# Four-head results scaled by reciprocal rows after the value product, GpSimd makes the normalised channels, projection chain a slot later

## The chip, the cores and the metric

One core of one Trainium2 chip runs the whole kernel. The metric is the device time of one launch in microseconds, lower is better. One core has TensorE (PE in the profile, its weight loads PEld), VectorE (DVE), ScalarE (ACT), GpSimd (POOL) and SyncE (SP), which issues all DMAs of this kernel. Each engine runs its own instructions in order; semaphores tie them together.

## What is computed

Sixteen images of 256 channels and 32 x 32 points pass through two layers. The first is attention with four heads of 64 channels and a residual, the second a group norm with eight groups, attention with one head over all 256 channels, a projection and a residual.

```python
# layer 0, x: (B, C, H, W), xt: (B, H*W, C)
qkv = xt @ Wp.T + bp                      # per head: 64 q, 64 k, 64 v
attn = softmax(einsum('bihd,bjhd->bijh', q, k) * 64 ** -0.5, axis=2)
res = einsum('bijh,bjhd->bihd', attn, v).reshape(B, -1, 256)
x = (res @ Wo.T + bo + xt)                # back to (B, C, H, W)
# layer 1
h = group_norm(x, norm_w, norm_b)         # 8 groups, eps 1e-5
q, k, v = split(einsum('oc,bchw->bohw', qkv_w, h))
attn = softmax(einsum('bnc,bcm->bnm', q, k) * 256 ** -0.5)
out = einsum('bnm,bmc->bnc', attn, v)
return x + einsum('oc,bchw->bohw', proj_w, out) + proj_b
```

## The kernel before

**Tiles and units.** A unit is one half (512 rows) of one head's attention: `("H", h, c)` is head `h`, half `c` of the first layer, `("L", 0, c)` of the second, written H21, L01 and so on below. A unit has four tiles of 128 rows by 1024 columns. A tile goes through five steps: TensorE makes its scores in one of two PSUM buffers `ring`; VectorE takes the negative row maximum; ScalarE writes the exponentials into `probs` and their row sums into `den`; GpSimd multiplies the tile by the reciprocal of its sums; TensorE transposes it in eight 128 x 128 blocks into two buffers `tbank` (`transposes`, L611), four blocks in each. ScalarE evicts each block row as an upper half and VectorE as a lower half (`pt_hi`, `pt_lo`), because every product is made of two- or three-term splits of the float32 values. Two slots later TensorE multiplies them with the values into `acc`; when a unit's four tiles are in, ScalarE and VectorE bring the 64 x 512 result into `o_f`, with the bias added there.

**Slots.** `SCHEDULE` (L72) is an order written out by hand. A stage is a row of slots, in each of which one tile is transposed. In a slot TensorE does, in this order: the values of the tile two slots back, a group product (`stat`), the slot's transposes, a filler product into `ring` (`fill`), and the scores of the tile six slots ahead. The first stage (`PRO`) prepares image 0, `BODY` runs fifteen times and finishes one image while it prepares the next, `LAST` finishes the last image. The 40 slots of `BODY` hold H21 in 0 to 3, H30, H31, H00, H01, H10, H11, then H20 in 28 to 31 (first scored in slot 22), L01 in 32 to 35, L00 in 36 to 39. The first three units are the rest of image n, the five after them belong to image n+1, and L01, L00 are the second layer of image n.

**Names in the schedule.** K0, K1, Q0, Q1, Va, Vb are the fillers that project image n+1 for head pairs 0 and 1; W0, W1 the output projection of the first layer, two halves of the channels; g0, g1 and va, vb the products of the second layer from the normalised channels. The `do` column lists tasks of the other engines: O0, O1a, O1b split the attention results of heads 0 and 1, of head 2 and 3's first half, and of their second half into `og_hi` (ScalarE) and `og_lo` (GpSimd), which W0 and W1 read; VS brings one head's values to their place (ScalarE's upper, VectorE's lower half); s0, s1 are ScalarE's sums of squares for the group norm; G1 and G2 are TensorE's tiny products that average the sums over a group (L597); between G2 and the channels GpSimd makes the affine factors `ga`, `gb` (L1021). m0, m1 make the normalised channels (VectorE, L930) in `o_f` and `x_stage`, h0, h1 split them into `chan_hi` (ScalarE) and `chan_lo` (GpSimd, L1032) for g0 and g1. y0, y1 split the next image's channels.

**Copies of K and Q.** The scores of a head pair need K's halves on other partitions: `duplicate_k` (L391) issues six copies on SP's queue once K's lower half is written, the last two only when the first four have landed; `stack_q` (L402) does three for Q. The score of a head of pair 1 (`scores`, L493 to L502) waits for `k_dup[1]` and `q_moved[1]`.

**Releases around the change.** The first transposes of a unit wait for the normalising of its last tile (L617):

```python
                if it == 0:

                    pe.wait_ge(norm_done, at.of_tile("norm_done", (u, IT - 1, 0)))
```

Of the kernel before, what the change touches and what calls it, by code (L numbers as in the profile page):

```python
# [62 lines left out]
def tiles_of(units, gen):  # L63
# [11 lines left out]
        {},  # L75
# [5 lines left out]
    LAST: (0, (12, 14),  # L81
        {14: "W0", 15: "W1", 18: "g0", 19: "g1", 20: "va", 22: "vb"},
        {16: "G1", 17: "G2"},
        {10: ["O1a"], 13: ["O1b"], 16: ["s0", "s1"], 17: ["m0", "m1", "h0", "h1"]}),
# [59 lines left out]
def norm_tiles(kind, s, late):  # L144

    if late:
        return [t for t in softmax_tiles(kind, s) if t[1] == IT - 1]
    if s == 0:
        return [] if kind == PRO else [(*t, 0) for t in NEXT_TILES[-2:]]
    return [t for t in softmax_tiles(kind, s - 1) if t[1] != IT - 1]  # L150
# [27 lines left out]
def tasks(kind, names):  # L178
# [13 lines left out]
    "norm_done": order_of(norm_order),  # L192
    "hi_done": order_of(lambda k: done_fills(k, NO_HI)),
# [15 lines left out]
class At:  # L209
# [35 lines left out]

    def ring_buffer(self, key):
        first = 0 if self.kind == PRO else len(ORDER["ring_full"][PRO])
        return (first + ORDER["ring_full"][self.kind].index(key)) % 2


def build_program(nc, x, Wp, bp, Wo, bo, norm_w, norm_b, qkv_w, proj_w, proj_b, out):
# [4 lines left out]
    with ctx:  # L256
# [37 lines left out]
        ident = sb("ident", [P, P])  # L294
# [5 lines left out]
        rden = sb("rden", [P, 2 * IT])  # L300
        csum = sb("csum", [P, CC])
# [9 lines left out]
        raw_wp = probs[:, 0:2, :].rearrange("p a (b c) -> p (a b) c", c=C)  # L311
        raw_wo = probs[:, 2, 0:2 * C].rearrange("p (a c) -> p a c", c=C)
        raw_pj = probs[:, 2, 2 * C:4 * C].rearrange("p (a c) -> p a c", c=C)
        raw_l1 = probs[:, 3:5, :].rearrange("p a (b c) -> p (a b) c", c=C)
        pj_t = probs[:, 5, 0:2 * C].rearrange("p (a c) -> p a c", c=C)

# [7 lines left out]
        norm_done = S["norm_done"]  # L324
# [5 lines left out]
        chain = sem("chain")  # L330
# [10 lines left out]
        def buf(unit, it):  # L341
            return unit[2] * IT + it

# [36 lines left out]
        def sp_part(sp, kind, n):  # L380
# [56 lines left out]
            if kind == LAST:  # L437
                load_residual(B - 1)
            else:
                duplicate_k(0)  # L440
                stack_q(0)
                if kind == BODY:
                    load_residual(n)
                stack_q(1)
                duplicate_k(1)
            if kind != LAST and not final_pass(kind, n):

                image = 1 if kind == PRO else n + 2
                if kind == PRO:
                    sp.wait_ge(q_moved[1], Q_COPIES * 16)  # L450
                else:
                    sp.wait_ge(split_lo, at.of("split_lo", "h1"))
                load_x(image, 0)
                sp.wait_ge(split_lo, at.of("split_lo", "y0"))
                load_x(image, 1)
            if kind != PRO:
                image = n if kind == BODY else B - 1
                for u in L1_UNITS:
                    sp.wait_ge(acc_done, at.of("acc_done", u))
                    cols = slice(u[2] * HALF, u[2] * HALF + HALF)  # L460
                    for cc in range(CC):
                        sp.dma_start(out_t[image, cc, :, cols], resid[:, cc, cols]).then_inc(stored, 16)
            if kind == LAST:
# [3 lines left out]
        def pe_part(pe, kind, n):  # L467
# [67 lines left out]
            def filler(name):  # L535
                dst = take_ring(name)
                if name in ("w0", "w1"):

                    if name == "w0":
                        pe.wait_ge(wp_loaded, 6 * 16)  # L540
                        pe.wait_ge(const_made, 5)
                    cc = int(name[1])
                    for t in range(6):
                        last = nc.tensor.transpose(dst[:, t * P:(t + 1) * P], raw_wp[:, t, cc * P:(cc + 1) * P], ident[:, :])
                elif name in ("w2", "w3"):
# [3 lines left out]
                    raw = raw_wo if name == "w2" else raw_pj  # L549
# [562 lines left out]
```

## Time and profile before

| | |
|---|---|
| median of 3 runs | 2882.38 us (2874.47, 2882.38, 2882.45) |
| profiled execution, its own time | 2880.54 us |
| its span in the trace | 2878.4 us |
| mean granted TensorE clock | 0.989 |
| busy: TensorE / VectorE / ScalarE / GpSimd | 95% / 70% / 63% / 51% |

The span is the time between the first and the last instruction in the trace of one execution; its own time, measured around it, is 2.1 us longer. TensorE is busy nearly everywhere, so the views to read are those that show where it is not: its waits by what ended them, and its instructions in order of time around such a wait. Busy shares of the other engines are averages over all slots and say little of a single one.

### The profile page before, as it was taken

To read this page: it belongs to the slowest core of one execution; us is meant where nothing else is said; L and a number is where in the kernel's file an instruction comes from. 1 tells how busy PE (TensorE), PEld (TensorE's weight loads), DVE (VectorE), ACT (ScalarE), POOL (GpSimd) and SP (SyncE) were. 2 spreads that over 40 slices of the span, in tenths; PEclk is the share of its full clock that TensorE was granted. 3 is DMA by queue.
4 is the path that set the end of the run, shared out by engine and by line. 5 is a ranking of instruction groups with operands and counts; after the bars stand their busy time and mean duration, and the time that the engine had idled before them with its cause. 6 is when DMAs were issued, how large, how long until landed. Compare 5 with 4: busy or idle time off the path is not lost.

```text
span 2878.4 us, 41175 instructions
## 1 busy us (share of the span) xinstructions
PE 2739.9 (95%) x15460; PEld 2269.5 (79%) x15460; DVE 2011.6 (70%) x3128; ACT 1811.6 (63%) x3147; POOL 1463.0 (51%) x825
## 2 busy tenths in 40 slices
PE   6899999999999999999999999999999999999978
PEld 4678878788787888878787787887878888787867
DVE  3786776767667586776867768676676866758653
ACT  3775765756667575665757657566675756657553
POOL 2654545545455454554545445454554545545442
PEclk8999999999999999999999999999999999999999
DMA  3220212102121021211202122021210212112000
GB/s 93 50 56 23 63 41 69 42 15 56 41 70 41 23 58 32 70 41 38 59 22 63 41 61 50 15 56 41 70 41 16 56 41 70 41 31 59 15 30 15
DMA packets 45814, 130.59 MB, mean 45 GB/s; under 512 B 8752, under 2 KB 10800, under 8 KB 45616
## 3 DMA queue, kind: packets, MB, share of 16 engines
q1 hardware_dynamic: 45616, 127.96, 17.3%
q8 instruction: 123, 2.02, 0.3%
q14 instruction: 75, 0.61, 0.1%
HBM read 35.66 MB, written 16.78 MB: 18 GB/s over the span
## 4 chain that ended last, share of the span: by engine, by line
PE 74%; DVE 10%; ACT 4%; DMA 4%; POOL 4%; issue 2%; SPq 1%; DVEq 0%; ACTq 0%
PE ring L474 41%; PE acc L474 13%; PE tbank L622 11%; PE acc L656 5%; PE acc L654 5%; DVE pt_lo L851 4%; POOL probs L1012 4%; DMA q_st<-o_f 2%; DVE negmax L954 2%; DMA k_ll<-k_ll 2%; DVE k_ll L854 1%; ACT k_hh L693 1%; ACT pt_hi L693 1%; SPq L389 1%; DVE o_f L941 1%
## 5 line engine op out<-in xcount | busy, mean ns | idle before, releaser
L1012 POOL TENSOR_TENSOR probs<-probs,rden 128x1024 f32<-128x1024 f32 x640 | 1214.1, 1905 | 1200.0 <-DVE rden L960 1200.0
L693 ACT ACTIVATE pt_hi<-tbank 128x512 fp32r<-128x512 f32 x1280 | 698.0, 596 | 565.6 <-PE tbank L622 556.1
L851 DVE TENSOR_TENSOR pt_lo<-tbank,pt_hi 128x512 fp32r<-128x512 f32 x1280 | 820.3, 682 | 259.6 <-ACT pt_hi L693 254.9
L954 DVE TENSOR_REDUCE negmax<-ring 128x1 f32<-128x1024 f32 x640 | 777.7, 1215 | 147.8 <-PE ring L474 145.2
L701 ACT ACTIVATE probs<-ring,negmax 128x1024 f32<-128x1024 f32 x640 | 717.6, 1121 | 142.7 <-DVE negmax L954 138.2
L622 PEld LDWEIGHTS tbank<-ident_word,probs_word 128*128 128x128 f32 x5120 | 505.0, 140 | 183.6 <-DVE pt_lo L851 84.2
L622 PE MATMUL tbank<-ident_word,probs_word 128*128 128x128 f32 x5120 | 539.0, 245 | 60.7 <-DVE pt_lo L851 46.3
L474 PE MATMUL ring<-k_hh,q_st 128*128 128x512 f32 x1024 | 432.6, 422 | 15.0 <-DMA q_st<-o_f 8.7
L474 PE MATMUL ring<-k_ll,q_st 128*128 128x512 f32 x1024 | 403.4, 394 | 0.0
L656 PE MATMUL acc<-pt_lo,v_st 128*128 128x512 f32 x1024 | 401.6, 392 | 0.0
L654 PE MATMUL acc<-pt_hi,v_st 128*128 128x512 f32 x1024 | 400.9, 392 | 0.0
L474 PEld LDWEIGHTS ring<-k_hh,q_st 128*128 128x128 f32 x1024 | 192.6, 188 | 58.5 <-issue 10.1
L654 PEld LDWEIGHTS acc<-pt_hi,v_st 128*128 128x128 f32 x1024 | 192.8, 188 | 42.6
L656 PEld LDWEIGHTS acc<-pt_lo,v_st 128*128 128x128 f32 x1024 | 192.7, 188 | 42.0 <-DVE pt_lo L851 0.2
L474 PEld LDWEIGHTS ring<-k_ll,q_st 128*128 128x128 f32 x1024 | 193.6, 189 | 27.3
L474 PE MATMUL ring<-chan_hi,og_hi 128*128 128x512 f32 x512 | 208.3, 407 | 0.0
L474 PE MATMUL acc<-pt_hi,v_hi 128*128 128x512 f32 x512 | 203.0, 396 | 0.9 <-DVE resid L947 0.9
L474 PE MATMUL ring<-chan_lo,og_hi 128*128 128x512 f32 x512 | 200.6, 392 | 0.0
L474 PE MATMUL ring<-chan_hi,og_lo 128*128 128x512 f32 x512 | 200.3, 391 | 0.0
L474 PE MATMUL acc<-pt_hi,v_lo 128*128 128x512 f32 x512 | 200.0, 391 | 0.0
L474 PE MATMUL acc<-pt_lo,v_hi 128*128 128x512 f32 x512 | 158.4, 391 | 0.0
L815 ACT ACTIVATE o_f<-acc 64x512 f32<-64x512 f32 x128 | 76.1, 594 | 106.8 <-PE acc L656 103.3
(105 smaller groups left out, 3536.0 us busy)
## 6 DMA issues: line engine op xcount, KB each, us to landing
k_hh<-k_hh SPq DMA_DIRECT2D x96, 256.0 KB, 2.9
k_ll<-k_ll SPq DMA_DIRECT2D x96, 256.0 KB, 4.3
resid<-in_x_dram SPq DMA_DIRECT2D x32, 512.0 KB, 4.8
out_dram<-resid SPq DMA_DIRECT2D x64, 256.0 KB, 2.2
x_stage<-in_x_dram SPq DMA_DIRECT2D x31, 512.0 KB, 3.7
q_st<-q_st SPq DMA_DIRECT2D x32, 256.0 KB, 4.0
q_st<-o_f SPq DMA_DIRECT2D x32, 256.0 KB, 4.7
q_st<-x_stage SPq DMA_DIRECT2D x32, 256.0 KB, 3.3
```

The costliest lines, as they stand in the source:

```text
L389: sp.dma_start(dst, src).then_inc(done, 16)
L474: last = nc.tensor.matmul(dst, lhs, rhs, start=start and i == 0, stop=stop and i == len(terms) - 1)
L622: last = nc.tensor.transpose(tbank[jt % 2][:, q * P:(q + 1) * P].bitcast(F32R), probs_word[:, buf(u, q), jt * P:(jt + 1) * P], ident_word[ ...
L654: nc.tensor.matmul(acc[u[2]][:, :], v, hi, start=first, stop=False)
L656: last = nc.tensor.matmul(acc[u[2]][:, :], v, lo, start=False, stop=final)
L693: return nc.scalar.activation(dst, src, ACT.Identity, **kw)
L701: nc.scalar.activation(probs[:, b, :], ring[at.ring_buffer(tile)][:, :], ACT.Exp, bias=negmax[:, b:b + 1], accum_out=den[:, b:b + 1]).then ...
L815: nc.scalar.activation(o_f[D * (h % 2):D * (h % 2) + D, h // 2, c * HALF:(c + 1) * HALF], acc[c][D:2 * D, :], ACT.Identity).then_inc(acc_l ...
L851: return nc.vector.tensor_tensor(dst, src, hi.bitcast(F32), ALU.subtract)
L854: return nc.vector.scalar_tensor_tensor(dst, src, bias, hi.bitcast(F32), ALU.add, ALU.subtract)
L954: nc.vector.tensor_reduce(negmax[:, b:b + 1], ring[at.ring_buffer(tile)][:, :], axis=AX.X, op=ALU.max, negate=True).then_inc(max_done, 1)
L1012: pool.tensor_tensor(probs[:, b, :], probs[:, b, :], rden[:, b:b + 1].to_broadcast([P, HW]), ALU.mult).then_inc(norm_done, 1)
```

## The change

**Four-head tiles are no longer normalised.** GpSimd's product with the reciprocals stays for the two L units alone. The transposes of an H unit wait for the exponentials of its last tile, the exponentials go unnormalised through the value product, and the finished 64 x 512 result is multiplied once by the reciprocals. For that VectorE makes one 128 x 4 reciprocal per unit (`rden_unit`). SP writes it to DRAM in two pieces of four-byte elements (`spread_row`), waits for both (`row_sent`), and reads the row back, broadcast to 64 partitions, into free space (`row_of`: `rden_row`, half of `x_stage`, a head of `q_st`, or `resid`). GpSimd multiplies (`o_scaled`), and O0, O1a, O1b and the lower halves of Q wait for that. The bias `bo` goes no longer into each result: it is sent once through Wo into `vecs` by a new small product in slot 10 of the first stage (`stat` "bo").

**Normalised channels.** m0 and m1 move from VectorE to GpSimd's `tensor_scalar`. ScalarE's upper halves h0, h1 no longer wait for them: ScalarE computes scale and bias itself from `resid`. GpSimd's lower half waits for both.

**Slots.** In `BODY`, O1a moves from slot 9 to 11, O1b from 13 to 15, VS from 15 to 14, W0 and W1 from 15, 16 to 16, 17, G1 from 17 to 18, G2 from 19 to 20, s0 and s1, m and h, g0 and g1 each a slot on. Q1 and K1 stay in 18 and 19. In `LAST` the chain moves a slot on too. The group product G1 uses `acc[0]` now.

**Set-up.** The weights' transposes run on words (`float32r`) with an identity that ScalarE makes early.

```diff
@@ SCHEDULE
     BODY: (0, None,
-        {0: "K0", 1: "Q0", 7: "Va", 9: "Vb", 15: "W0", 16: "W1", 18: "Q1", 19: "K1", 22: "g0", 23: "g1", 26: "va", 30: "vb"},
-        {17: "G1", 19: "G2"},
-        {9: ["O1a"], 13: ["O1b"], 15: ["VS"], 17: ["s0"], 18: ["s1"], 19: ["m0", "h0"], 20: ["m1", "h1"], 34: ["y0"], 37: ["y1"], 38: ["O0"]}),
+        {0: "K0", 1: "Q0", 7: "Va", 9: "Vb", 16: "W0", 17: "W1", 18: "Q1", 19: "K1", 23: "g0", 24: "g1", 26: "va", 30: "vb"},
+        {18: "G1", 20: "G2"},
+        {11: ["O1a"], 14: ["VS"], 15: ["O1b"], 18: ["s0"], 19: ["s1"], 20: ["m0", "h0"], 21: ["m1", "h1"], 34: ["y0"], 37: ["y1"], 38: ["O0"]}),
...
@@ norm_tiles
     if late:
-        return [t for t in softmax_tiles(kind, s) if t[1] == IT - 1]
+        return [t for t in softmax_tiles(kind, s) if t[0][0] == "L" and t[1] == IT - 1]
...
@@ sp_part
+            def spread_row(u, gen=0, reuse=None):
+                sp.wait_ge(rden_unit, at.of("rden_unit", (u, gen)))
+                row, cols = rows[u[2]].rearrange("(t p) -> p t", p=P), u[2] * IT
+                sp.dma_start(row[:, 0:2], rden[:, cols:cols + 2], allow_slow_non_contiguous=True).then_inc(row_sent, 16)
+                if reuse:
+                    sp.wait_ge(S[reuse[0]], at.of(*reuse))
+                sp.dma_start(row[:, 2:4], rden[:, cols + 2:cols + 4], allow_slow_non_contiguous=True).then_inc(row_sent, 16)
+                sp.wait_ge(row_sent, 32 * at.of("rden_unit", (u, gen)))
+                part = row_rows(u)
+                sp.dma_start(row_of(kind, u)[part, :], rows[u[2]:u[2] + 1].to_broadcast([part.stop - part.start, HALF])
+                             ).then_inc(row_back[u[2]], 16)
...
+            elif kind == BODY:
+                duplicate_k(0)
+                stack_q(0)
+                spread_row(H30)
+                load_residual(n)
+                spread_row(H31, reuse=("o_scaled", H21))
+                spread_row(H00, reuse=("o_scaled", H30))
+                spread_row(H01, reuse=("o_scaled", H31))
+                stack_q(1)
+                duplicate_k(1)
+                spread_row(H10, reuse=("ring_full", (H11, IT - 1, 0)))
+                if another:
+                    sp.wait_ge(split_lo, at.of("split_lo", "h1"))
+                    load_x(image, 0)
...
@@ transposes
-                    pe.wait_ge(norm_done, at.of_tile("norm_done", (u, IT - 1, 0)))
+                    if u[0] == "L":
+                        pe.wait_ge(norm_done, at.of("norm_done", (u, IT - 1, 0)))
+                    else:
+                        pe.wait_ge(exp_done, at.of_tile("exp_done", (u, IT - 1, 0)))
@@ act_part
-                        act.wait_ge(acc_done, at.of("acc_done", ("H", 3, "ab".index(name[2]))))
+                        act.wait_ge(o_scaled, at.of("o_scaled", ("H", 3, "ab".index(name[2]))))
...
-                    act.wait_ge(h_done, at.of("h_done", f"m{cc}"))
-                    if kind == BODY and cc == 0:
-                        act.wait_ge(ring_full, at.of("ring_full", "K1"))
-                    upper(chan_hi[:, cc, :], stage_of(name)).then_inc(split_hi, 1)
+                    if cc == 0:
+                        act.wait_ge(affine_done, at.of("affine_done", "affine"))
+                        if kind == BODY:
+                            act.wait_ge(ring_full, at.of("ring_full", "K1"))
+                    upper(chan_hi[:, cc, :], resid[:, cc, :], bias=gb[:, cc:cc + 1],
+                          scale=ga[:, cc:cc + 1]).then_inc(split_hi, 1)
@@ pool_part
+                    if name in ("m0", "m1"):
+                        cc = int(name[1])
+                        full_width()
+                        if cc == 0:
+                            pool.wait_ge(affine_done, at.of("affine_done", "affine"))
+                        elif kind == BODY:
+                            pool.wait_ge(q_moved[1], projections(kind, n) * Q_COPIES * 16)
+                        pool.tensor_scalar(stage_of(f"h{cc}"), resid[:, cc, :], ga[:, cc:cc + 1], gb[:, cc:cc + 1],
+                                           ALU.mult, ALU.add).then_inc(h_done, 1)
...
+                for u in finished(slots, s):
+                    if u[0] == "H":
+                        part = row_rows(u)
+                        o = o_f[part, u[1] // 2, u[2] * HALF:(u[2] + 1) * HALF]
+                        if behind:
+                            pool.wait_ge(*behind)
+                        pool.wait_ge(row_back[u[2]], 16 * at.of_unit(f"row_back{u[2]}", u))
+                        pool.wait_ge(acc_done, at.of("acc_done", u))
+                        pool.tensor_tensor(o, o, row_of(kind, u)[part, :], ALU.mult).then_inc(o_scaled, 1)
```

**Order on ScalarE, slots 13 to 16 of `BODY`.** `o_f<-acc` takes over half of a finished unit, `pt_hi` are the evictions of the transposes, `probs,den` the exponentials, `og_hi` is O1b and `v_st<-x_stage` VS. Before:

```order
L815 ACTIVATE o_f<-acc 64x512 [waits pv_done]
L693 ACTIVATE pt_hi<-tbank 128x512 [waits pv_done,t_full] x2
L701 ACTIVATE probs,den<-ring,negmax 128x1024 [waits t_full,max_done]
L693 ACTIVATE og_hi<-o_f 128x512 [waits acc_done]
L693 ACTIVATE pt_hi<-tbank 128x512 [waits pv_done,t_full] x2
L701 ACTIVATE probs,den<-ring,negmax 128x1024 [waits t_full,max_done]
L693 ACTIVATE pt_hi<-tbank 128x512 [waits pv_done,t_full] x2
L701 ACTIVATE probs,den<-ring,negmax 128x1024 [waits t_full,max_done]
L693 ACTIVATE v_st<-x_stage 128x8x64 [waits hi_done,pv_done]
```

And now:

```order
L901 ACTIVATE o_f<-acc 64x512 [waits pv_done]
L779 ACTIVATE pt_hi<-tbank 128x512 [waits pv_done,t_full] x2
L787 ACTIVATE probs,den<-ring,negmax 128x1024 [waits t_full,max_done]
L779 ACTIVATE pt_hi<-tbank 128x512 [waits pv_done,t_full] x2
L787 ACTIVATE probs,den<-ring,negmax 128x1024 [waits t_full,max_done]
L779 ACTIVATE v_st<-x_stage 128x8x64 [waits hi_done,pv_done]
L779 ACTIVATE pt_hi<-tbank 128x512 [waits pv_done,t_full] x2
L787 ACTIVATE probs,den<-ring,negmax 128x1024 [waits t_full,max_done]
L779 ACTIVATE og_hi<-o_f 128x512 [waits o_scaled]
```

O1b and VS have changed places: VS is behind the exponential of slot 14, O1b behind that of slot 15.

**Order on TensorE around G2.** `acc<-spread,gmean` is G2, `chan` with `wp` is K1, `k_hh`/`k_ll` with `q_st` a tile's scores, `pt` with `v_st` the values. Before, from slot 19:

```order
L474 MATMUL acc<-spread,gmean 128x2
L622 MATMUL tbank<-ident_word,probs_word 128x128 x8
L474 MATMUL ring<-chan_hi,wp_hi 128x512
L474 MATMUL ring<-chan_lo,wp_hi 128x512
L474 MATMUL ring<-chan_hi,wp_lo 128x512
L474 MATMUL ring<-chan_hi,wp_hi 128x512
L474 MATMUL ring<-chan_lo,wp_hi 128x512
L474 MATMUL ring<-chan_hi,wp_lo 128x512
```

And now, from slot 20:

```order
L548 MATMUL acc<-spread,gmean 128x2
L708 MATMUL tbank<-ident_word,probs_word 128x128 x8
L548 MATMUL ring<-k_hh,q_st 128x512
L548 MATMUL ring<-k_ll,q_st 128x512
L548 MATMUL ring<-k_hh,q_st 128x512
L548 MATMUL ring<-k_ll,q_st 128x512
L740 MATMUL acc<-pt_hi,v_st 128x512
L742 MATMUL acc<-pt_lo,v_st 128x512
L740 MATMUL acc<-pt_hi,v_st 128x512
L742 MATMUL acc<-pt_lo,v_st 128x512
L708 MATMUL tbank<-ident_word,probs_word 128x128 x8
```

K1 stood behind G2 and stands ahead of it now, a slot earlier; behind G2 come only scores, values and transposes until g0.

**Order on GpSimd from G2 on.** Four small products make `ga` and `gb`, then the channels and their lower halves; now:

```order
L1129 TENSOR_TENSOR rstd<-varp,mhalf 128x2 [waits stat_taken,o_scaled]
L1129 TENSOR_TENSOR ga<-rstd,vecs 128x2 [waits chain]
L1129 TENSOR_TENSOR gam<-ngm,ga 128x2 [waits chain]
L1129 TENSOR_TENSOR gb<-vecs,gam 128x2 [waits chain]
L1141 TENSOR_SCALAR o_f<-resid,ga,gb 128x1024 [waits affine_done]
L1155 TENSOR_TENSOR chan_lo<-o_f,chan_hi 128x1024 [waits h_done,split_hi]
L1141 TENSOR_SCALAR x_stage<-resid,ga,gb 128x1024 [waits q_moved1]
L1155 TENSOR_TENSOR chan_lo<-x_stage,chan_hi 128x1024 [waits h_done,split_hi]
```

The two `TENSOR_SCALAR` rows are new here; they stood on VectorE.

## Rows read from the trace of the kernel before

**Rows 1.** The page's first part: busy us, share of the span, instructions.

```profile
PE 2739.9 (95%) x15460; PEld 2269.5 (79%) x15460; DVE 2011.6 (70%) x3128; ACT 1811.6 (63%) x3147; POOL 1463.0 (51%) x825
```

**Rows 2.** Stretches: from:to, length, busy (instructions) by engine, clock, DMA share, GB/s.

```profile
1007.60:1183.60 176.00, 170.62 (x964) 141.75 (x964) 125.41 (x196) 112.62 (x196) 91.37 (x51) 0.99 0.18 46
1089.60:1093.40 3.80, 3.80 (x12) 2.94 (x11) 1.77 (x4) 1.21 (x2) 2.86 (x2) 0.55 0.56 171
2789.50:2793.30 3.80, 3.80 (x11) 2.97 (x10) 0.00 (x0) 0.00 (x0) 0.00 (x0) 0.55 0.00 0
```

**Rows 3.** TensorE's waits, whole span: for what, us in total, times, longest.

```profile
PE tbank L622 <- DVE pt_lo L851: 46.3, 36, 2.6
...
PE tbank L622 <- POOL probs L1012: 10.2, 35, 1.9
...
PE ring L474 <- DMA q_st<-o_f: 8.7, 8, 3.4
```

**Rows 4.** TensorE in order of time, G2 to g0: start, us, instruction, [wait ahead].

```profile
1073.50 0.35 PE L474 MATMUL acc<-spread,gmean 128*128 128x2 f32 x2 [0.42 <-ACT o_f L795]
...
1074.41 0.46 PE L474 MATMUL ring<-chan_hi,wp_hi 128*128 128x512 f32 x1
...
1077.23 0.39 PE L474 MATMUL ring<-k_hh,q_st 128*128 128x512 f32 x1
...
1087.79 1.14 PE L622 MATMUL tbank<-ident_word,probs_word 128*128 128x128 f32 x8 [1.81 <-DVE pt_lo L851]
1088.90 0.47 PE L474 MATMUL ring<-chan_hi,a_hi 128*128 128x512 f32 x1
...
1093.32 0.39 PE L474 MATMUL ring<-k_hh,q_st 128*128 128x512 f32 x1
```

**Rows 5.** SP's queue in order of time: first and last copies of K1.

```profile
1079.89 1.10 SPq L389 DMA_DIRECT2D k_hh<-k_hh  x2
...
1087.15 0.60 SPq L389 DMA_DIRECT2D k_ll<-k_ll  x1
```

**Rows 6.** The tile k_ll, 1075 to 1100 us: its copies from issue to landing.

```profile
DMA to landing us min/median/max: 3.6/3.7/4.3
```

**Rows 7.** TensorE in order of time, slots 12, 13 and 15, with W0.

```profile
1046.05 0.87 PE L622 MATMUL tbank<-ident_word,probs_word 128*128 128x128 f32 x8 [0.20 <-POOL probs L1012]
...
1048.68 0.79 PE L622 MATMUL tbank<-ident_word,probs_word 128*128 128x128 f32 x8
...
1054.18 0.79 PE L622 MATMUL tbank<-ident_word,probs_word 128*128 128x128 f32 x8
1054.80 0.47 PE L474 MATMUL ring<-og_hi,wo_hi 128*128 128x512 f32 x1
```

**Rows 8.** Groups by form: instruction, count, busy us, mean ns, idle before and releaser.

```profile
L1012 POOL TENSOR_TENSOR probs<-probs,rden 128x1024 f32<-128x1024 f32 x640 | 1214.1, 1905 | 1200.0 <-DVE rden L960 1200.0
...
L954 DVE TENSOR_REDUCE negmax<-ring 128x1 f32<-128x1024 f32 x640 | 777.7, 1215 | 147.8 <-PE ring L474 145.2
L701 ACT ACTIVATE probs<-ring,negmax 128x1024 f32<-128x1024 f32 x640 | 717.6, 1121 | 142.7 <-DVE negmax L954 138.2
L693 ACT ACTIVATE pt_hi<-tbank 128x512 fp32r<-128x512 f32 x1280 | 698.0, 596 | 565.6 <-PE tbank L622 556.1
...
L1032 POOL TENSOR_TENSOR og_lo<-o_f,og_hi 128x512 fp32r<-128x512 f32 x32 | 41.3, 1290 | 51.2 <-ACT og_hi L693 51.2
L1032 POOL TENSOR_TENSOR chan_lo<-o_f,chan_hi 128x1024 fp32r<-128x1024 f32 x17 | 40.2, 2366 | 72.5 <-ACT chan_hi L693 72.5
...
L693 ACT ACTIVATE og_hi<-o_f 128x512 fp32r<-128x512 f32 x32 | 20.6, 645 | 0.8 <-DVE o_f L941 0.8
...
L851 DVE TENSOR_TENSOR v_st<-x_stage,v_st 128x512 fp32r<-128x512 f32 x16 | 11.3, 705 | 1.7 <-ACT v_st L693 1.7
```

**Rows 9.** DMA issues of the whole span: count, KB each, median us to landing.

```profile
probs<-in_L_conv_Wp_dram SPq DMA_DIRECT2D x6, 128.0 KB, 2.8
...
vecs<-in_L_conv_norm_w_dram SPq DMA_DIRECT2D x1, 1.0 KB, 2.1
```

More of the change, by code:

```diff
@@ L146, in norm_tiles, with rden_units @@
     if late:
[L147 to L150 removed]
+        return [t for t in softmax_tiles(kind, s) if t[0][0] == "L" and t[1] == IT - 1]
+    return [t for t in softmax_tiles(kind, s - 1) if t[0][0] == "L" and t[1] != IT - 1] if s else []
+def rden_units(kind, s=None):
+    if s is None:
+        return [r for k in range(len(SLOTS[kind])) for r in rden_units(kind, k)]
+    return [(t[0], t[2]) for t in softmax_tiles(kind, s) if t[0][0] == "H" and t[1] == IT - 1]
 def softmax_order(kind):
@@ L192 @@
     "norm_done": order_of(norm_order),
+    "rden_unit": order_of(lambda k: rden_units(k)),
+    "row_back0": order_of(lambda k: [r for r in rden_units(k) if r[0][2] == 0]),
+    "row_back1": order_of(lambda k: [r for r in rden_units(k) if r[0][2] == 1]),
+    "o_scaled": order_of(lambda k: [u for u in per_slot(k, finished) if u[0] == "H"]),
     "hi_done": order_of(lambda k: done_fills(k, NO_HI)),
@@ new lines, in store @@
+            def store(u):
+                sp.wait_ge(acc_done, at.of("acc_done", u))
+                cols = slice(u[2] * HALF, u[2] * HALF + HALF)
+                image = n if kind == BODY else B - 1
+                for cc in range(CC):
+                    sp.dma_start(out_t[image, cc, :, cols], resid[:, cc, cols]).then_inc(stored, 16)
+            another = kind != LAST and not final_pass(kind, n)
+            image = 1 if kind == PRO else n + 2
+            H21, H30, H31, H00, H01, H10, H11, H20 = REST_UNITS + heads(0, 1) + [("H", 2, 0)]
@@ L440, in sp_part @@
+            if kind == PRO:
                 duplicate_k(0)
                 stack_q(0)
-                if kind == BODY:
-                    load_residual(n)
+                spread_row(H00)
                 stack_q(1)
                 duplicate_k(1)
[L446 to L453, printed above, removed]
+                if another:
+                    load_x(image, 0)
+                spread_row(H01)
+                spread_row(H10, reuse=("ring_full", (H11, IT - 1, 0)))
@@ L454, in sp_part @@
                 sp.wait_ge(split_lo, at.of("split_lo", "y0"))
                 load_x(image, 1)
[L456 to L463, printed above, removed]
+                spread_row(H11, reuse=("o_scaled", H01))
@@ L989, in dve_part @@
                     reciprocal(tile)
+                for u, gen in rden_units(kind, s):
+                    cols = slice(buf(u, 0), buf(u, 0) + IT)
+                    dve.wait_ge(exp_done, at.of("exp_done", (u, IT - 1, gen)))
+                    if kind != PRO or u not in (("H", 0, 0), ("H", 0, 1)):
+                        dve.wait_ge(row_back[u[2]], 16 * (at.of(f"row_back{u[2]}", (u, gen)) - 1))
+                    nc.vector.reciprocal(rden[:, cols], den[:, cols]).then_inc(rden_unit, 1)
         def pool_part(pool, kind, n):
```

139 lines of the change are left out of this document (99 added, 40 removed).

## The prediction, made before the changed kernel was run

> **What bounds the kernel now.** I read the page's busy times first: TensorE is busy 2739.9 of 2878.4 us, no other engine above 70% [rows 1]. The reader sees a kernel that is TensorE's own work plus the places where TensorE waits. One image of the loop takes 176.0 us, fifteen times [rows 2]; the rest is the first and the last stage. The waits of TensorE come next: 46.3 us for VectorE's lower halves, 10.2 us for GpSimd's normalised tiles, 8.7 us for the copies of Q [rows 3]. Then TensorE's timeline around the longest wait: the second group product starts at 1073.50, g0 at 1088.90, and the transposes ahead of g0 have waited 1.81 us for VectorE [rows 4]. I read these waits as VectorE's two normalised channels standing in front of the lower halves of the transposed tiles.
>
> So the stage from G2 to g0 is the place where the change can earn most, GpSimd's 10.2 us is next, and whatever it delays elsewhere is paid at full price, since TensorE has no slack of its own. I write slot 12 for the twelfth step of one image and tr(12), sc(12) for its transposes and the score product issued in it.
>
> **The change part by part.** *Normalising four-head tiles goes.* Of 640 GpSimd products of 1905 ns [rows 8], 512 go. They lie beside TensorE except where a unit's first transposes wait for the last: 35 waits, 10.2 us [rows 3]. Thirty are 0.2 us each, two per image as at 1046.05, and the transposes behind one take 0.87 instead of 0.79 [rows 7]: 0.28 each, **-0.6 us per image**. The other 4.2 us lie in the first and last stage, about -5 with their restarts. What is late next there are the exponentials, two slots earlier, so nothing.
>
> *The reciprocal rows.* Each unit adds two small writes, a wait and one broadcast on SP's queue, and one 64x512 product on GpSimd. The nearest rows are a load of 256 four-byte pieces, 2.1 us to landing, and a 128 KB load, 2.8 [rows 9]: some 6 us per unit with the issues. Rows are ready two to eight slots before their unit's sum is finished, so this costs nothing; behind SP's waits stand copies of Q and K, but at those points the rows are already out: the row of the sixth unit goes at slot 14, Q's second copies at slot 18. Bounds: a gain of 0.4 us per image (the copies of Q, 8.7 us over 8 waits [rows 3], no longer share the queue with the residual's load) and, on the other side, the rival below. The product itself is priced by the 128x512 row, 1.29 us [rows 8].
>
> By the Trainium skill (DMA: Bandwidth & Descriptors, Rules for kernel authors) a transfer whose last dimension is not contiguous becomes one descriptor per element, which speaks against these rows; the row of 256 pieces at 2.1 us agrees that it is bearable, and the sum stays.
>
> *The projection a slot on, its second half two.* Before, O1b is split in slot 13 and W0 follows tr(15) at 1054.80, 0.62 after tr(15) began, without a wait [rows 7]. Now O1b is split in slot 15, behind the value part VS that moved to slot 14, and W0 stands in slot 16. From tr(14): 0.4 to its first block, half of the 0.79 [rows 7]; two evictions of 0.6, the exponential 1.12, VS 0.65 on ScalarE (O1b's row, of the same size), then 0.7 for its lower half on VectorE [rows 8]: 4.05. tr(15) comes one slot after tr(14), 2.63 as from 1046.05 to 1048.68 [rows 7], so VectorE starts the next maximum 1.4 after tr(15); maximum 1.2, exponential 1.12, O1b's upper half 0.65, GpSimd's lower half 1.29 [rows 8] end 5.7 after tr(15). TensorE is there after one slot of 2.63 and the 0.62 of the transposes: 3.25, and would wait 2.4. If VectorE is not late, ScalarE's chain alone (0.4, 1.2, 1.12, 0.65, 1.29) ends at 4.65 and gives 1.4. I take **+2.2 us per image**, nearer the first, since VectorE has VS's lower half in every image; the longest that I can argue is 2.5.
>
> *The normalised channels on GpSimd, and K1 ahead of G2.* VectorE loses its two products, so the lower halves come on time and most of the 46.3 us goes. From G2 to g0 were 15.4 us [rows 4], of which K1's twelve matmuls, 1074.41 to 1077.23, were 2.8 [rows 4]: 12.6 to compare. Now K1 stands before G2. The four-head unit H20 is first scored in slot 22. That score needs the six copies of K1's halves, which start when K1's lower half is written. In the trace they start at 1079.89, the last is issued at 1087.15 [rows 5] and lands 3.6 to 4.3 us later [rows 6]: 10.9 to 11.6 us, I take 11.2. Before, sc(22) came at 1093.32 [rows 4], behind G2, K1 and g0, 13.4 us after the copies began, so they were hidden with 2.2 to spare. Now ScalarE does K1's upper half and then s1, which G2 waits for, while VectorE writes K1's lower half; so the copies begin at about G2. From G2 TensorE has the rest of slot 20 (1.9), slot 21 (2.6), values and tr(22) (1.6), and perhaps 0.8 of waiting for lower halves: sc(22) is reached 6.9 after G2 and waits until 11.2, some **4.3 us**. Then score, values and tr(23), 2.6: g0 at 13.8 against 12.6, so **+1.2 us per image** where the freed VectorE should have gained. Ends: 0.8 and 1.7. GpSimd's own chain stays under it: affine values by about 3.6 after G2, two products of at most 1.9 (probs row) and two lower halves of 2.37 [rows 8] end at 12.1, before 13.8.
>
> *The clock.* At 1089.6 to 1093.4, behind those waits, the granted clock is 0.55, which is the lower level, 1.2 GHz, for part of g0 [rows 2]; its twelve matmuls take 4.42, 1088.90 to 1093.32, where K1's took 2.82 [rows 4], so a spell costs 1.6 us. Going through g0 of all images I count six of fifteen with it. In the last stage the same stands behind a wait of some 3.6 us [rows 2]. A wait of 4.3 us in every image makes it fifteen: 9 x 1.6 = **+14 us**; the ends are -10 (none) and +38 (also behind W0 in every image).
>
> The Trainium skill (TensorE: Matmul & The Clock Gate, The HAM clock gate) says the gate halves the array's rate after an idle stretch; the 0.55 behind the 3.6 us wait agrees, and by the rule alone the shorter W0 wait would not add a spell, so the +14 stands.
>
> *First and last stage.* -5 from GpSimd; +1.3 for the row product, which lies open before W0 in the last stage; there the two channel products stand before both lower halves, 2m + 4.7 against some 6.6 before, with m between 1.2 (half of the chan_lo row, which reads two tensors) and 1.9 (the probs row) [rows 8]: +0.5 to +1.9. I take m = 1.35, nearer the first as m reads one tensor: +0.8. Together -2.9. Weight transposes and the folded bias lie behind the weights' loads: nothing.
>
> **The sum.** 15 x (-0.6 + 2.2 + 1.2) = +42; clock +14; ends -3: +53. The profiled execution took 2880.5 us, 1.9 under the median of 2882.4, so I forecast **2933 us**.
>
> **The rivals.** *A, faster: K1's copies are out in time.* Then g0 is set by GpSimd: 3.6 + 2 x 1.35 + 2 x 2.37 = 11.0 after G2 against 12.6, -1.6; with W0's +2.2 and -0.6 it is nothing per image, the half-clock spells go (-10), and the ends give -3: 2868. It decides where the copies end within 6.9 us of K1's lower half. Against it: the first pair of issues to the last issue alone is 7.3 us [rows 5]. For it: the load of x that shared their end is later now. *B: W0 does not wait,* because O1b is through earlier than I count: 15 x (-0.6 + 1.2) + 14 - 3 = +20: 2901. Against it: ScalarE's order puts O1b behind slot 15's exponential. *C: the small pieces are slow.* If a row takes three times 6 us, GpSimd's product and O1a, O1b or the seventh unit wait, and SP holds K's copies back; 2 us more per image than my forecast: 2963. Against it: 2.1 us per load [rows 9]. *D: a half-clock spell also behind W0* in every image, 15 x 1.6 = +24: 2957.
>
> **How the numbers follow.** Forecast 0.56, A 0.14, B 0.12, C 0.07, D 0.11. A measurement tells about 0.3%, 8.6 us, from no change. A at 2868 lies just below 2872 and splits: 0.10 faster, 0.04 same. The lowest part of B's bounds gives 0.03 same. Faster 0.10, same 0.07, slower 0.83. The forecast's bounds (W0 1.4 to 2.5, g0 0.8 to 1.7, Q's copies -0.4, clock 0 to +24) run from 2895 to 2955; with B at its lower bounds (-6, -6: 2889) and D and C at the top the range is 2888 to 2963, which leaves out A and the tail of C.
>
> **What would show it.** Right: TensorE's waits list a wait of about 4 us per image for the copies of k_ll at the score after tr(22), one of 1 to 2 us for GpSimd's og_lo at W0, none for probs in four-head units, and g0's stretch at a clock near 0.55 in nearly every image; period 178 to 180 us. Wrong: a period below 176, or g0 waiting for chan_lo and not for the copies (A), W0 directly behind tr(16) (B), GpSimd waiting for a row (C).

## The result, and the profile after

The changed kernel takes 3013.55 us (median of 4 runs, 3012.08 to 3015.87) against 2879.74 us for the kernel before (4 runs): 1.0468 of it, 95% interval 1.0453 to 1.0484. It is 134 us slower; 53 were forecast, and the time lies 50 us above the range. The direction was right, the size was not.

The first part of the page after (busy us, share, instructions), then TensorE's waits over the whole span:

```profile
span 3012.8 us, 41223 instructions
...
PE 2775.5 (92%) x15476; PEld 2310.8 (77%) x15476; DVE 1953.1 (65%) x2713; ACT 1817.4 (60%) x3147; POOL 698.3 (23%) x473
```

```profile
PE ring L548 <- DMA k_ll<-k_ll: 64.5, 15, 7.0
PE tbank L708 <- DVE pt_lo L941: 43.5, 37, 13.3
PE ring L548 <- POOL og_lo L1155: 32.0, 16, 8.9
PE ring L548 <- DMA q_st<-o_f: 24.6, 16, 5.8
...
PE ring L548 <- DVE og_lo L941: 2.5, 1, 2.5
```

Against [rows 1], GpSimd's load has halved, as intended, and TensorE is busy 36 us longer with practically the same matmuls: most of that is time at the lower clock (the table below). Against [rows 3], the wait for normalised tiles (10.2 us) is gone. In its place stand three waits that the kernel before had not or hardly: 15 for K1's copies, 16 for O1b's lower half, and for Q's copies three times as much as before (24.6 against 8.7). The line for `pt_lo` looks unchanged, but is another: one wait of 13.3 us lies in the first stage. The wait of 2.5 us for VectorE's `og_lo` is new as well; it lies in the last stage.

One image of the loop, TensorE in order of time (start, us, instruction, [wait ahead]). First W0, in slots 15 and 16:

```profile
1478.71 1.03 PE L708 MATMUL tbank<-ident_word,probs_word 128*128 128x128 f32 x8 [0.53 <-DVE pt_lo L941]
1481.28 0.47 PE L548 MATMUL ring<-og_hi,wo_hi 128*128 128x512 f32 x1 [1.54 <-POOL og_lo L1155]
...
1482.84 0.63 PE L548 MATMUL ring<-og_hi,wo_lo 128*128 128x512 f32 x1
```

Then from G2 to the score of slot 22, which answers [rows 4]:

```profile
1504.48 0.38 PE L548 MATMUL acc<-spread,gmean 128*128 128x2 f32 x2 [0.52 <-ACT o_f L879]
1504.73 0.84 PE L708 MATMUL tbank<-ident_word,probs_word 128*128 128x128 f32 x8
...
1510.79 1.13 PE L708 MATMUL tbank<-ident_word,probs_word 128*128 128x128 f32 x8 [0.76 <-DVE pt_lo L941]
1515.86 0.76 PE L548 MATMUL ring<-k_hh,q_st 128*128 128x512 f32 x1 [3.94 <-DMA k_ll<-k_ll]
1516.42 0.63 PE L548 MATMUL ring<-k_ll,q_st 128*128 128x512 f32 x1
```

SP's queue at the same place, which answers [rows 5]: K1's copies, and behind them H10's reciprocal row (two writes, then the broadcast):

```profile
1504.65 1.11 SPq L423 DMA_DIRECT2D k_hh<-k_hh  x2
...
1511.95 0.60 SPq L423 DMA_DIRECT2D k_ll<-k_ll  x1
1512.59 0.59 SPq L475 DMA_DIRECT2D rden_rows<-rden  x1
1513.23 1.24 SPq L478 DMA_DIRECT2D rden_rows<-rden  x1
1521.53 0.47 SPq L481 DMA_DIRECT2D q_st<-rden_rows  x1
```

The copies begin 0.17 us after G2 and the last is issued 7.3 us later, as forecast; TensorE gets to the score 7.4 us after G2 and waits. And the row's broadcast is issued 7.1 us after its second write was: SP stands still for that time.

The stretches (from:to, length, busy by engine, clock, DMA share, GB/s): the whole image, four microseconds of W0, four behind the wait for K1. They answer [rows 2].

```profile
1424.60:1605.10 180.50, 171.66 (x968) 143.22 (x966) 121.66 (x170) 113.21 (x197) 43.59 (x29) 0.97 0.24 50
1482.00:1486.00 4.00, 4.00 (x12) 3.09 (x12) 0.10 (x1) 0.00 (x0) 0.00 (x0) 0.57 0.00 0
1515.60:1519.60 4.00, 3.74 (x10) 2.89 (x11) 1.23 (x1) 0.00 (x0) 0.90 (x1) 0.50 0.00 0
```

The granted clock is 0.57 and 0.50: for most of the first stretch and all of the second the level is 1.2 GHz. Counted by matmuls that take 0.43 instead of 0.23 us, such a spell stands behind K1's wait in all fifteen images and behind W0's in eleven, some seven matmuls each; three images have one behind the wait for Q's copies. The kernel before had a spell in six of its fifteen images, in g0. The waits do not decide it alone: there the same two, of 0.91 and 1.8 us, stand ahead of g0 in all fifteen images, and here the four images without a spell at W0 have the waits of 0.5 and 1.54 us too.

The table gives the mean over images 2 to 14, in us per image, from TensorE's timeline: the time from one matmul's start to the next, less what it takes at the upper clock (0.2285 for 128x512, 0.0785 for a transposed block), put down to the wait that the row names. Such a term is a little longer than the wait itself, since the start-up behind it is in it. "Matmuls slowed" counts the 128x512 matmuls that take about 0.43, "transposes slowed" all that the transposed blocks take beyond 0.0785 without a named wait. The last two lines are the time up to the loop, and from the last K0 to the end less one period.

| | before | after | K1 early | O1b first | 16-byte rows | all three |
|---|---|---|---|---|---|---|
| period | 175.1 | 182.0 | 178.3 | 179.9 | 180.3 | 173.9 |
| K1's copies | 0 | 4.84 | 0 | 5.01 | 4.33 | 0 |
| W0 for O1b | 0 | 1.95 | 1.93 | 0 | 1.92 | 0 |
| Q's copies | 0.36 | 1.36 | 1.40 | 1.51 | 0.64 | 0.70 |
| lower halves | 3.04 | 1.76 | 2.30 | 1.61 | 1.62 | 1.25 |
| normalised tiles | 0.71 | 0 | 0 | 0 | 0 | 0 |
| G2 for the sums | 0.58 | 0.68 | 1.61 | 0.68 | 0.68 | 1.61 |
| g0 for GpSimd | 0 | 0 | 0.78 | 0 | 0 | 0.72 |
| matmuls slowed | 0.60 | 2.68 | 1.32 | 1.60 | 2.32 | 0.52 |
| transposes slowed | 3.19 | 2.49 | 3.01 | 2.47 | 2.57 | 2.67 |
| up to the loop | 129.4 | 147.8 | 149.4 | 147.3 | 135.6 | 128.0 |
| last stage and rest | 122.2 | 133.1 | 133.3 | 136.1 | 129.3 | 131.1 |

The profiled executions differ by 134.0 us (3014.5 and 2880.5). By the table: 15 x 6.9 = 103 in the loop, to which the first image adds 2, 18 before it, 11 behind it. Of the 11, W0's wait is 5.4 (8.9 us against 3.6) and 3.8 come behind g0, the wait for VectorE's `og_lo` among them.

Where the 18 are: SP's queue in the first stage, and ScalarE and TensorE around 110 us.

```profile
96.75 0.59 SPq L475 DMA_DIRECT2D rden_rows<-rden  x1
101.30 0.36 SPq L478 DMA_DIRECT2D rden_rows<-rden  x1
109.62 0.47 SPq L481 DMA_DIRECT2D q_st<-rden_rows  x1
110.13 0.58 SPq L418 DMA_DIRECT2D x_stage<-in_x_dram  x1
```

```profile
115.72 1.06 ACT L779 ACTIVATE chan_hi<-x_stage 128x1024 fp32r<-128x1024 f32 x1 [13.24 <-DMA x_stage<-in_x_dram]
```

```profile
118.04 1.35 PE L708 MATMUL tbank<-ident_word,probs_word 128*128 128x128 f32 x8 [13.32 <-DVE pt_lo L941]
```

The second load of x stands behind H10's row on SP's queue; ScalarE stands in y1 for 13.24 us and evicts nothing; TensorE stands for 13.32. The releaser named there is the last link of this chain, not its cause.

### The profile page after: what moved, and what is told of

It reads as the page before. It is cut to its first block, busy times and chain, and to the rows that moved or that the text cites. A ratio compares the mean times of both kernels' runs of the same rounds, so it can differ in the third digit from the quotient of the medians.

```text
span 3012.8 us, 41223 instructions
## 1 busy us (share of the span) xinstructions
PE 2775.5 (92%) x15476; PEld 2310.8 (77%) x15476; DVE 1953.1 (65%) x2713; ACT 1817.4 (60%) x3147; POOL 698.3 (23%) x473
## 4 chain that ended last, share of the span: by engine, by line
PE 68%; DMA 14%; DVE 8%; SPq 4%; ACT 3%; issue 2%; POOL 1%; DVEq 0%; ACTq 0%; POOLq 0%
PE ring L548 39%; PE acc L548 12%; PE tbank L708 8%; DMA k_ll<-k_ll 7%; DMA q_st<-o_f 4%; PE acc L742 4%; PE acc L740 4%; SPq L423 3%; DVE negmax L1038 3%; DVE pt_lo L941 2%; DMA rden_rows<-rden 2%; DVE k_ll L944 1%; ACT k_hh L779 1%; POOL og_lo L1155 1%; DVE x_stage L944 1%
## 5 line engine op out<-in xcount | busy, mean ns | idle before, releaser
L708 PEld LDWEIGHTS tbank<-ident_word,probs_word 128*128 128x128 f32 x5120 | 511.9, 141 | 154.5 <-DVE pt_lo L941 58.1
L708 PE MATMUL tbank<-ident_word,probs_word 128*128 128x128 f32 x5120 | 532.9, 245 | 46.0 <-DVE pt_lo L941 43.5
L548 PE MATMUL ring<-k_hh,q_st 128*128 128x512 f32 x1024 | 443.3, 433 | 92.4 <-DMA k_ll<-k_ll 64.5
L548 PE MATMUL ring<-k_ll,q_st 128*128 128x512 f32 x1024 | 414.7, 405 | 0.0
L740 PE MATMUL acc<-pt_hi,v_st 128*128 128x512 f32 x1024 | 409.9, 400 | 0.0
L742 PE MATMUL acc<-pt_lo,v_st 128*128 128x512 f32 x1024 | 409.8, 400 | 0.0
L1118 POOL TENSOR_TENSOR probs<-probs,rden 128x1024 f32<-128x1024 f32 x128 | 242.6, 1896 | 423.4 <-DVE rden L1049 423.4
L548 PEld LDWEIGHTS ring<-k_hh,q_st 128*128 128x128 f32 x1024 | 199.1, 194 | 132.8 <-issue 68.7
L548 PEld LDWEIGHTS ring<-k_ll,q_st 128*128 128x128 f32 x1024 | 201.0, 196 | 29.5
L1167 POOL TENSOR_TENSOR o_f<-o_f,rden_row 64x512 f32<-64x512 f32 x64 | 81.8, 1278 | 508.5 <-DVE o_f L1026 482.7
```

What stands on the lines that cost most here:

```text
L548: last = nc.tensor.matmul(dst, lhs, rhs, start=start and i == 0, stop=stop and i == len(terms) - 1)
L708: last = nc.tensor.transpose(tbank[jt % 2][:, q * P:(q + 1) * P].bitcast(F32R), probs_word[:, buf(u, q), jt * P:(jt + 1) * P], ident_word[ ...
L740: nc.tensor.matmul(acc[u[2]][:, :], v, hi, start=first, stop=False)
L742: last = nc.tensor.matmul(acc[u[2]][:, :], v, lo, start=False, stop=final)
L1118: pool.tensor_tensor(probs[:, b, :], probs[:, b, :], rden[:, b:b + 1].to_broadcast([P, HW]), ALU.mult).then_inc(norm_done, 1)
L1167: pool.tensor_tensor(o, o, row_of(kind, u)[part, :], ALU.mult).then_inc(o_scaled, 1)
```

## The experiments

My theory after the result: three losses lie beside each other. The slots expose K1's copies; ScalarE's order (VS, then O1b) makes W0 wait; and a reciprocal row of 512 four-byte pieces holds SP's queue, which makes loads and copies late. The rival to the first and third: the pieces slow every copy, K's too, and there is only one cause.

**K1 early.** Three edits in the changed kernel:

```diff
-        {0: "K0", 1: "Q0", 7: "Va", 9: "Vb", 16: "W0", 17: "W1", 18: "Q1", 19: "K1", 23: "g0", ...
+        {0: "K0", 1: "Q0", 7: "Va", 9: "Vb", 12: "K1", 16: "W0", 17: "W1", 18: "Q1", 23: "g0", ...
@@ act_part, h0
-                            act.wait_ge(ring_full, at.of("ring_full", "K1"))
+                            act.wait_ge(ring_full, at.of("ring_full", "Q1"))
@@ sp_part, BODY
                 spread_row(H00, reuse=("o_scaled", H30))
+                duplicate_k(1)
                 spread_row(H01, reuse=("o_scaled", H31))
                 stack_q(1)
-                duplicate_k(1)
```

> The changed kernel with K1 in slot 12 instead of 19, its copies issued ahead of H01's reciprocal row, and h0 waiting for Q1 in place of K1. Theory (the schedule exposes K1's copies): TensorE's wait for k_ll, 64.5 us in the changed kernel, goes to nearly nothing, and the half-clock spell behind it (about 1 us per image) goes too; instead g0 waits for GpSimd's second lower half, which ends 10.7 us after G2 while TensorE without that wait is there after about 9: some 1.7 us per image. Net 4.8 - 1.7 + 1 = 4 us per image, 15 x 4 = 60: about 2954 us (2945 to 2970). Rival (the pieces of the reciprocal rows slow every copy on the queue): K's copies, now next to the row of H00, take longer still, and a wait for them of over 2 us per image stays: above 2985 us.

Measured: 2960.72 us, 53 us less. TensorE's waits have no line for `k_ll` copies any more; its first ones, and G2 and g0 of one image:

```profile
PE tbank L708 <- DVE pt_lo L941: 48.6, 62, 14.1
PE ring L548 <- POOL og_lo L1155: 33.3, 16, 10.3
PE ring L548 <- DMA q_st<-o_f: 24.7, 16, 6.1
PE acc L548 <- ACT o_f L879: 24.6, 16, 2.9
...
PE ring L548 <- POOL chan_lo L1155: 13.5, 16, 9.0
```

```profile
1484.36 0.38 PE L548 MATMUL acc<-spread,gmean 128*128 128x2 f32 x2 [1.45 <-ACT o_f L879]
...
1495.03 0.47 PE L548 MATMUL ring<-chan_hi,a_hi 128*128 128x512 f32 x1 [0.23 <-POOL chan_lo L1155]
```

The copies' wait is gone, though they now run beside a row's pieces: it came from the place of K1, and as the cause of this wait the rival falls. G2 to g0 takes 10.67 us, where the changed kernel has 15.2 to 18.9; rival A of the prediction had 11.0 for a kernel whose copies are out in time. The gain is smaller than 60 because G2 itself now waits 0.9 us longer for ScalarE's sums, which K1's twelve matmuls had covered, and the lower halves 0.5 us longer.

**O1b ahead of VS.**

```diff
-        {11: ["O1a"], 14: ["VS"], 15: ["O1b"], 18: ["s0"], ...
+        {11: ["O1a"], 14: ["O1b"], 15: ["VS"], 18: ["s0"], ...
```

> The changed kernel with O1b in slot 14 and VS in slot 15, nothing else. Theory (W0 waits for O1b behind ScalarE's order): the wait of W0 for og_lo, 1.94 us per image, goes to under 0.3, with it the 0.5 to 0.67 us ahead of the transposes before it and the half-clock spell in W0 (about 1 us): 3 to 3.6 us per image, 45 to 54 us: about 2964 us (2955 to 2975). Rival (W0 waits for the reciprocal row or GpSimd's scaling of H31, not for ScalarE's order): the wait stays above 1.5 us and the time within 6 us of 3014.

Measured: 2985.13 us, 28 less.

```profile
PE ring L548 <- DMA k_ll<-k_ll: 66.6, 15, 8.1
...
PE ring L548 <- POOL og_lo L1155: 11.2, 1, 11.2
```

Of W0's 16 waits one is left, the last stage's: ScalarE's order was the cause. The size was missed. Wait and half-clock spell give 1.95 + 1.08 per image, but 0.47 come back as a wait for the exponentials and the last stage is 3 us longer. The wait of 0.5 us for lower halves ahead of W0 is gone in nine images; in the other six one of 0.85 to 1.95 us stands in its place.

**16-byte rows.** A partition's four reciprocals are one piece of 16 bytes, and GpSimd reads the row with a stride:

```diff
-                row, cols = rows[u[2]].rearrange("(t p) -> p t", p=P), u[2] * IT
-                sp.dma_start(row[:, 0:2], rden[:, cols:cols + 2], ...
-                sp.dma_start(row[:, 2:4], rden[:, cols + 2:cols + 4], ...
+                row, cols = rows[u[2]].rearrange("(p t) -> p t", p=P), u[2] * IT
+                sp.dma_start(row[0:D, :], rden[0:D, cols:cols + IT]) ...
+                sp.dma_start(row[D:P, :], rden[D:P, cols:cols + IT]) ...
@@ pool_part
-                        pool.tensor_tensor(o, o, row_of(kind, u)[part, :], ALU.mult)
+                        o4 = o.rearrange("p (t q) -> p t q", t=IT)
+                        pool.tensor_tensor(o4, o4, row_of(kind, u)[part, :].rearrange("p (q t) -> p t q", t=IT), ALU.mult)
```

> The changed kernel with each reciprocal row written as 128 pieces of 16 bytes (two writes of 64) instead of 512 pieces of 4 bytes (two of 256); GpSimd reads the row back with a stride of four elements. Theory (a row takes 9 us from its first write to its broadcast, and SP holds loads and Q's copies behind it): 9 falls to 3 to 5 us; the first stage loses its 13 us wait (-10), the last some -6, Q's copies -1 us per image; TensorE's wait for K's copies stays at 4.3 to 4.8 us per image: about 2983 us (2972 to 2992). Rival (the pieces themselves slow the copies of K): the wait for k_ll falls below 3.5 us per image and the time below 2965. If GpSimd is slow with the stride, its scaling takes clearly more than 1.28 us, without effect on the end.

Measured: 2971.30 us, 42 less, just below the expected range. A row on SP's queue, and TensorE's waits:

```profile
1154.02 0.45 SPq L475 DMA_DIRECT2D rden_rows<-rden  x1
1154.51 0.60 SPq L478 DMA_DIRECT2D rden_rows<-rden  x1
1156.98 0.46 SPq L481 DMA_DIRECT2D q_st<-rden_rows  x1
```

```profile
PE ring L548 <- DMA k_ll<-k_ll: 57.4, 15, 4.4
PE tbank L708 <- DVE pt_lo L941: 30.7, 37, 6.4
PE ring L548 <- POOL og_lo L1155: 28.3, 16, 5.2
...
PE ring L548 <- DMA q_st<-o_f: 12.3, 14, 3.5
```

From the end of the second write's issue to the broadcast's issue the median over 128 rows is 8.5 us in the changed kernel and 1.5 here. The first stage loses 12 us, the last 4, and the loop 25, since its images become even: 178.3 to 181.1 us, where the changed kernel has four of 183.8 to 187.0 among thirteen. K1's wait stays and is now 3.5 to 4.4 us in every image, so the pieces are not its cause; in the changed kernel it is 3.8 to 4.2 in thirteen images and 6.97 and 6.59 in two. What is long in the uneven images is a copy, not SP's order. The landing times (us from issue, min/median/max) of K's lower halves in the changed kernel's image from 693.8, which has the wait of 6.97, and in the ordinary one from 1424.6; then those of Q in the image from 877.6, which has a wait of 5.8, and in that from 1424.6:

```profile
DMA to landing us min/median/max: 3.7/4.6/6.8
```

```profile
DMA to landing us min/median/max: 3.7/4.3/5.0
```

```profile
DMA to landing us min/median/max: 2.8/4.3/8.4
```

```profile
DMA to landing us min/median/max: 2.8/4.0/4.7
```

The copies are issued as far from K0 or G2 as in other images; a row's pieces are issued right behind the last one, in these images as in all. The strided product takes 1.54 us instead of 1.28, where GpSimd has time.

**All three.** The three edits, and in the first stage `load_x(image, 1)` ahead of H10's row.

> All three edits together, and in the first stage the second load of x ahead of H10's row. Theory: the three losses are separate and add: 3014 - 60 - 50 - 31 - 3 = about 2870 us (2855 to 2890), period near 174 us per image, half-clock spells in few images. Rival (one is hidden behind another, or a new wait, GpSimd's lower halves ahead of g0, takes most of it): 2900 us or more.

Measured: 2867.89 us (10 runs, 2865.26 to 2870.64), 0.9955 of the kernel before (interval 0.9943 to 0.9967): a little faster than the kernel before, and clear of the noise. Made one by one the three edits give 53, 28 and 42; this kernel is 146 below the changed one. Of the 22 that the single runs do not add up to, the table shows 8 up to the loop (128.0 against 135.6) and some 8 in the loop (its periods fall by 8.1 together, by 7.5 in the sum of the three). One image of it, same columns as the stretches above:

```profile
1400.00:1573.90 173.90, 169.24 (x970) 141.19 (x969) 121.96 (x172) 113.60 (x199) 45.71 (x29) 1.00 0.23 53
```

**All three, but rows of 4-byte pieces.** The same kernel with the changed kernel's rows.

> The combined kernel (K1 in slot 12, O1b ahead of VS, second load of x earlier in the first stage) with the rows written again in pieces of 4 bytes. Theory (a row of 512 pieces holds SP's queue for 8.5 us, and Q's copies and loads behind it are late, in some images by 5 us and more): some 30 to 40 us over the 2868 of the combined kernel with 16-byte pieces, 2897 to 2910, with images of uneven length. Rival (with K's copies out early SP's queue has room, and the pieces cost in the first and last stage alone): 2878 to 2885, images of even length.

Measured: 2896.41 us (3 runs, 2890.98 to 2903.12), 28 more, just below the theory's range and well above the rival's. The first stage takes 7 us more; two of thirteen images take 181.5 and 180.2 us where the others take 173.4 to 174.8, which, with 5 us in the first image, is all that the loop loses. With 16-byte rows none is above 175.0. The two are the fifth and the eleventh, in which Q's copy lands late in the changed kernel too; why in just these is open. K1's six copies run beside a row in both of these kernels: from first issue to last landing they take 12.6 us (median) with 4-byte rows and 10.9 with 16-byte ones. So the pieces do slow copies beside them, here without a wait, as K1 is early.

**Rows of 8-byte pieces.** As all three, with 256 pieces of 8 bytes per row.

> The combined kernel with rows written in 256 pieces of 8 bytes (two writes of 128), GpSimd reading with a stride of two. Theory (a row's time goes with the number of pieces: 8.5 us at 512, 1.5 at 128): some 3.5 to 4.5 us from the last write to the broadcast, 2870 to 2885. Rival (it goes with their size in another way): a time near 8.5, and then about as with 4 bytes, or near 1.5, and 2868.

Measured: 2869.00 us. From the write's issue to the broadcast's the median is 3.1 us, between 1.5 (128 pieces) and 8.0 (512, in the kernel with all three and 4-byte pieces). More and smaller pieces take longer; number and size change together here, with the same bytes, so the runs do not say which of the two it is. Nor do the two writes of a row add up: in ten rows of the kernel with 4-byte pieces the second is issued 3 to 5 us behind the first, and SP waits for 7.5 to 8.5 us from there all the same, so one write of 256 pieces takes that alone. The changed kernel's row from 96.75, shown above, is such a one. At 3.1 us one image of thirteen takes 177.5 us, because of a copy of Q that lands late; the others take 173.4 to 174.9, as with 16 bytes.

**Channels on VectorE.** As all three, m0 and m1 back on VectorE.

> The combined kernel with 16-byte pieces, m0 and m1 back on VectorE. Theory (VectorE's lower halves were what TensorE waited for): the wait for pt_lo rises from 1.25 us per image to some 3, g0's wait for GpSimd (0.7) goes or shrinks: 0.5 to 1.7 us per image slower, 2875 to 2893. Rival (GpSimd's chain is the longer one and VectorE now has room): 2855 to 2866.

Measured: 2868.79 us, no difference from 2867.89; both expectations missed. Lower halves wait 1.61 us per image instead of 1.25, and g0 no longer waits for GpSimd (0.39 for the wait itself, 0.72 with the start-up behind it): the two waits cancel, and the period is the same to 0.01 us. The move of the channels to GpSimd is worth nothing in this kernel.

**The slots alone, in the kernel before.** No reciprocal rows; tiles normalised by GpSimd.

```diff
-        {..., 18: "Q1", 19: "K1", 22: "g0", 23: "g1", ...},
-        {17: "G1", 19: "G2"},
-        {..., 17: ["s0"], 18: ["s1"], 19: ["m0", "h0"], 20: ["m1", "h1"], ...}),
+        {..., 18: "Q1", 19: "K1", 23: "g0", 24: "g1", ...},
+        {17: "G1", 20: "G2"},
+        {..., 17: ["s0"], 19: ["s1"], 20: ["m0", "h0"], 21: ["m1", "h1"], ...}),
```

> The kernel before, with tiles normalised by GpSimd and no reciprocal rows, in which only s1, G2, m0, m1, h0, h1, g0 and g1 stand a slot later, so that K1 is ahead of G2 and g0 behind the score of slot 22. Theory (the slots alone expose K1's copies): a wait for k_ll of 2.5 to 4.5 us per image appears at that score and half-clock spells with it; 2 to 3 us per image, 2910 to 2930. Rival (the wait comes from the rows on SP's queue): no wait for k_ll over 0.5 us per image and a time within 10 us of 2882.

Measured: 2918.28 us, 1.0125 of the kernel before (interval 1.0096 to 1.0155). The time is the theory's; the wait is smaller:

```profile
PE tbank L622 <- DVE pt_lo L851: 52.7, 21, 3.1
PE ring L474 <- DMA k_ll<-k_ll: 17.9, 15, 1.4
```

A wait for K1's copies appears in all fifteen images without any row on SP's queue, 1.2 us each. It is shorter than 2.5 because TensorE comes later to the score: VectorE still makes the channels there, and in every image some 3.1 us of waiting for lower halves lie ahead of it. The matmuls slowed by the lower clock rise from 0.60 to 1.38 us per image.

## Why the prediction was wrong

By its own steps:

- *Normalising goes, -0.6 per image.* Right: the 0.71 is gone and nothing is late in its place.
- *K1 ahead of G2, a wait of 4.3 us.* Right in place, cause and size: 64.5 us over 15 waits is 4.3 each, and the copies begin at G2 as forecast. G2 to g0 takes 15.7 us (median) where the step had 13.8; some 1.4 of the difference are the seven slow matmuls of the spell, which the prediction counts under the clock. The two experiments on K1 and the slots show the cause.
- *W0 waits, +2.2.* Right: 1.54 for `og_lo` by the row above and 0.53 for the transposes before it; the cause shown by exchanging O1b and VS.
- *The clock, +14.* Failed by half. The step took one half-clock spell per image, behind K1's wait, and left the one behind W0 to rival D. The first is in all images, the second in eleven of fifteen: slowed matmuls rise by 2.08 us per image, 31 us in all, the spells behind Q's copies included. The prediction set aside a spell behind W0 in the sentences on the Trainium skill (TensorE: Matmul & The Clock Gate, The HAM clock gate): by the rule alone, it said, the shorter wait would not add one. The row of W0, 0.57 behind two waits of 0.53 and 1.54 us, shows that this was no ground: the kernel before had a spell in six of fifteen images behind waits of 0.91 and 1.8 us [rows 4], shorter than the 2.2 forecast for W0.
- *The reciprocal rows, nothing.* Failed, and the largest miss. A row was priced at 6 us from a load of 256 four-byte pieces that took 2.1 us [rows 9]; writes of as many pieces of the same size to DRAM take 8.5 us (median) to come back to SP, and the broadcast another 4.1. The load was no price for the write. In the loop the sentence on SP's order held: K's and Q's copies are issued when they were. But in four of thirteen images one of them lands late, and in the first and last stage, which the step did not go through at all, a row does stand in the way: the load of x behind H10's row (13 us), H31's row ahead of the last W0 (8.9 us against 3.6). Rows of 16 bytes give back 42 us.
- The Trainium skill (DMA: Bandwidth & Descriptors, Rules for kernel authors) counts one descriptor for each element of such a transfer and spoke against these rows. The runs agree that more and smaller pieces cost more: 8.0, 3.1 and 1.5 us for 512, 256 and 128 of them. The prediction used one short load to set the rule aside.
- *The ends, -3.* Failed: +18 and +11. The first stage is the rows: 16-byte pieces give back 12 there, the load of x ahead of H10's row another 8. In the last stage 16-byte pieces give back 4; the other 7, 3.8 of them behind g0, stay in that run, and no run shows their cause.
- *The rivals.* D had the clock nearest: 14 + 24 = 38 us for spells, where 31 were measured (2957 by its sum). C had small pieces that are slow, by about as much as they are, and was given 0.07; it laid their 2 us per image on GpSimd and K's copies in every image, where they fall on a few images and on the two ends. A turned out right as arithmetic: with K1's copies out in time G2 to g0 takes 10.67 us, and with the other two repairs the kernel is faster than before. That A's 2868 is the time of that kernel is chance: A keeps W0's wait and has no row that costs anything. B did not happen.

Of the miss of 80 us, the rows' pieces are 42 by the run with 16-byte rows; in that kernel the slowed matmuls are still 1.72 us per image above before, 26 us, 12 more than the forecast's 14; the load of x behind a row is the 8 us between its first stage and that of all three edits together. The remaining 18 no run assigns; the last stage, in that kernel still 7 us longer than before, has part of them.

## What to carry to other kernels

When a step is moved to make room, look at the distance of every transfer from its first use, not only at the steps that wait for the moved one: here K1 did not move at all, the work behind it did. Price a small strided write from a write of such pieces, not from a load: here 256 four-byte pieces took 2.1 us in and some 8 us out. Price with it everything behind it on the issuing queue: SP's wait for the round trip held up a load of x that had nothing to do with it, at 13 us. A wait of two microseconds on TensorE can cost most of that again in matmuls at the lower clock (seven matmuls, 1.4 us, behind W0's), so add a spell to it until a row shows that the clock stays up.

## What was not expected of the hardware

A row of 512 four-byte pieces in two writes to DRAM takes 8.0 to 9.0 us from the end of the second issue to SP's next instruction (medians of four kernels; longest in the changed kernel 12.7), 256 eight-byte pieces 3.1 and 128 sixteen-byte pieces 1.5, with the same 2 KB each time. GpSimd's 64x512 product takes 1.28 us reading a row in order, 1.30 with a stride of two elements and 1.54 with a stride of four. The granted clock falls to the lower level behind two waits of mostly 0.53 and 1.54 us that end some 2.6 us apart, in eleven of fifteen images; in the other four the same waits leave it up.
